# Attention over sixteen images on one core: q and k placed in unit 8, one Newton step in each of three units, and pieces of step 1 at other places

## The chip, the core and the metric

The kernel runs on one core of a Trainium2 chip. A core has four engines that compute, each with an instruction stream of its own: TensorE (PE in the profile; PEld is its loading of weights), VectorE (DVE), ScalarE (ACT) and GpSimd (POOL). SyncE (SP) issues the DMAs here. The engines wait for one another through semaphores. The metric is the device time of one execution in microseconds, lower is better. A run's time is that of a whole execution; the median of several runs is compared.

## The reference

Sixteen images of 32 x 32 tokens with 512 channels each go through one attention layer with a residual:

```python
xn = silu(group_norm(x, gn_scale, gn_offset))      # 32 groups of 16 channels, per image
q, k, v = split(xn @ w_qkv, 3)                     # 8 heads of 64
sim = (q * 64 ** -0.5) @ k.T                       # 1024 x 1024 per head
out = softmax(sim) @ v
result = out @ w_out + b_out + x
```

All of it is float32. The kernel gets there with pairs of float16 numbers, a high part and a low part (the rest), so a product becomes three matmuls: high by high, high by low, low by high.

## The kernel before

**Steps and units.** The attention of an image `b` is four steps of 16 units, one step for each pair of heads. A unit `v = 16 * s + u` holds 256 keys by 512 queries of one head: score matmuls into a bank of `ST`, exponentials of them, and, two units later, their products with `V` summed in `PV`. A place is written (step, unit). `step(b, s, ...)` exists once for each engine, with the same loops; what an engine does in a unit stands in that order in its own function. No scheduler moves anything: tables of (step, unit) at the top of the file say where the smaller pieces go. Two images are one round of a loop; image 0's steps 0 and 1 are ahead of the loop, the last ones behind it.

**TensorE** (`step`, `scores`, `times_v`, `side`, `turns`, `maxima`): in each unit the scores (L1318, L1319) and the weighted values of the unit two before (L1348). Even units also have the matmuls of the next pair for row maxima (L1218: first head into `TP`, second into `ST`) and the first half of a "side job" in the bank `SD` (L1203); odd units have its second half. A side job makes q or k of the next pair ("qk"), an output block of the image before ("out", units 4 to 11 of steps 0 and 1) or v of the next image (steps 2 and 3). `TURNS` says in which units it transposes: in (0,1), (0,5), (0,7) and (0,9) the four blocks of the next image's x, from the one tile `x_in` (L1276).

**ScalarE**: in each unit two exponentials of the scores, to `P32` (L740) and to `Ph` (L743); then, if the unit has one, the copy of a side job ("qk" at L697, "v" at L702; "out" has none), a transposed block (L712), and `silu_z` (L724) and `silu_tanh` (L731). An exponential waits until VectorE and GpSimd have read the same `P32` buffer of two units before.

**VectorE**: its half of `Pl = P32 - Ph` (`low_probs`, L976), the row maxima (L919 for the first head, L926 for the second), the rest of the side jobs (L864, L869, L876), sums of the weighted values every fourth unit (L984 to L986), statistics of the next image, and `gated` (L962), which multiplies z by tanh + 1.

**GpSimd**: its half of `Pl` (L620), the scaling of outputs (L630, every fourth unit), and for the next image the deviations, `newton` (L568 to L575: three Newton steps for one over the root), `coefficients` (L581 to L592), then for each of eight pieces the high part of the normalised x (`high_xn`, L603) and one unit later the low part (`low_xn`, L597). `add_bias` (L608) adds the bias to a block of the residual. Ahead of low parts and biases it waits until VectorE has done `low_probs` of the unit before.

**SyncE** runs through the same units, but holds at nothing except the waits ahead of its DMAs; they are issued in that order. `load_x(b + 1, i)` (L415) loads block i of the next image into `x_in` as soon as TensorE has transposed block i - 1. `place` (L448, L451) copies q and k of the next pair from `QK` to the layouts `QK1` and `QK2` that the scores use: six DMAs, after the last of the pair's side jobs has been drained (`cnt.mark["qk"]`, the job of unit 2). `store` (L437) waits for VectorE to have drained an output block, `load_res` (L421) fetches the next residual block when the store from its buffer has landed, `place_shift` (L457, L461) carries the shifts of the softmax.

Who waits for the copies of `place`: TensorE at the first scores of the next step, and ScalarE and VectorE ahead of the next "qk" job, unit 13, which overwrites `QK`.

The tables that the change touches, as they were:

```python
AGGREGATE_AT, NEWTON_AT = (0, 14), (1, 5)
Z_AT = [(1, 8), (1, 10), (1, 12), (1, 14), (2, 2), (2, 4), (2, 8), (2, 10)]
TANH_AT = [(1, 9), (1, 11), (1, 12), (2, 0), (2, 2), (2, 6), (2, 8), (2, 10)]
GATE_AT = [(1, 11), (1, 13), (1, 15), (2, 1), (2, 3), (2, 7), (2, 9), (2, 11)]
LATE_BIAS_AT = {(1, 0): 4, (1, 4): 5, (1, 8): 6, (1, 10): 7}
```

Of the kernel before, what the change touches and what calls it, by code (L numbers as in the profile page):

```python
# [31 lines left out]
NEWTON = 3  # L32
# [123 lines left out]

BN_AT = {(0, 7): (0, 2), (0, 9): (4, 6), (0, 11): (1, 3), (0, 12): (5,), (0, 13): (7,)}
DEVIATION_AT = (1, 2)
AGGREGATE_AT, NEWTON_AT = (0, 14), (1, 5)
Z_AT = [(1, 8), (1, 10), (1, 12), (1, 14), (2, 2), (2, 4), (2, 8), (2, 10)]  # L160
TANH_AT = [(1, 9), (1, 11), (1, 12), (2, 0), (2, 2), (2, 6), (2, 8), (2, 10)]
GATE_AT = [(1, 11), (1, 13), (1, 15), (2, 1), (2, 3), (2, 7), (2, 9), (2, 11)]
BIAS_AT = {(3, 4): 0, (3, 6): 1, (3, 10): 2, (3, 12): 3}
LATE_BIAS_AT = {(1, 0): 4, (1, 4): 5, (1, 8): 6, (1, 10): 7}


def halves_at(step, u):
# [69 lines left out]
def conv_attention(nc, x, gamma, beta, w_qkv, w_out, b_out, out):  # L237
# [4 lines left out]
    with ctx:  # L242
# [154 lines left out]
        def _(sp):  # L397
# [72 lines left out]
            def step(b, s, cnt, first=False, last=False):  # L470
                for u in range(16):
                    for use in unit_part(s, u, last):
                        cnt.passed(use)
                    if u % 2 == 0:
                        for use in unit_job(s, u, first, last):
                            cnt.passed(use)
                    if s == 0 and not last:
                        if u in (1, 5, 7):
                            load_x(b + 1, (1, 5, 7).index(u) + 1)
                    if s == 0 and u == 12:  # L480
                        move_v(b)
                    if s == 1 and u == 0 and not first:
                        load_res(b - 1, 7)
                    if s == 2 and u == 4:
                        for t in range(0 if last else 4):
                            load_res(b, t)
                    if last and s in (1, 2) and u == 2:
                        load_end(s - 1)
                    if u == 5 and not (last and s == 3):
                        place((s + 1) % 4, cnt)  # L490
                    if s == 3 and u == 14 and not isinstance(b, int):
                        load_x(b + 2, 0)
                    for pair, qb in unit_shift(s, u, last):
                        if qb == 7:
                            place_shift(b, pair, 1)
                    for pair, qb in unit_shift(s, u - 2, last):
                        if qb == 3:
                            place_shift(b, pair, 0)
                    if u % 2 == 1:
                        for use in unit_job(s, u, first, last):  # L500
                            if use[0] == "out":
                                store(b - 1, use[1], cnt.side)
                                if 1 <= use[1] <= 3:
                                    load_res(b - 1, use[1] + 3)
# [10 lines left out]
            with nc.Fori(0, B // 2 - 1, engines=[sp.engine], hint_back_edge=True) as two:  # L515
                b, now = two * 2, cnt.later(two * 2)
# [22 lines left out]
        def _(pool):  # L539
# [20 lines left out]
                pool.wait_ge(dev_step, 2 * image + 2)  # L560
                nc.gpsimd.tensor_tensor(vd, dev2, mv[:, :, 1], ALU.add).then_inc(dev_ready, 1)

            def newton(image):

                n = 4 * NEWTON * (image - 1)
                pool.wait_ge(guess_ready, image + 1)
                for i in range(0, 4 * NEWTON, 4):
                    nc.gpsimd.tensor_tensor(nt[:, 0, :], root, root, ALU.mult).then_inc(newton_step, 1)  # L568
                    pool.wait_ge(newton_step, n + i + 1)
                    nc.gpsimd.tensor_tensor(nt[:, 1, :], nt[:, 0, :], half_v, ALU.mult).then_inc(newton_step, 1)  # L570
# [64 lines left out]
            def step(b, s, par, first=False, last=False):  # L635
                for u in range(16):
# [4 lines left out]
                        normalise(b, v // 4 - 1)  # L641
                    if (s, u) == DEVIATION_AT and not last:
                        deviations(b + 1, TOPS_TO_MEAN + Count.PER_IMAGE["top"] * b)
                    if (s, u) == NEWTON_AT and not last:
                        newton(b + 1)
                        coefficients(b + 1)
                    high, low = halves_at(s, u)
                    if (low and not last) or ((s, u) in BIAS_AT and not last) or ((s, u) in LATE_BIAS_AT and not first):
# [10 lines left out]
                    if (s, u) in LATE_BIAS_AT and not first:  # L659
                        add_bias(b - 1, LATE_BIAS_AT[s, u])  # L660

# [6 lines left out]
            with nc.Fori(0, B // 2 - 1, engines=[pool.engine], hint_back_edge=True) as two:  # L668
                b = two * 2
# [819 lines left out]
```

## Time and profile before

| what | value |
|---|---|
| median of 3 runs | 3549.29 us (3547.53 to 3552.13) |
| profiled execution: time, span | 3555.4 us, 3553.7 us |
| mean granted TensorE clock | 0.994 |
| TensorE busy | 3437.8 us (97% of the span) |
| VectorE, ScalarE, GpSimd busy | 2910.8, 2710.1, 2068.3 us |
| DMA queue of SyncE | 239.94 MB, 25.9% of 16 engines' span |

The span reaches from the first to the last instruction; the time of the execution has a little around it. "Busy" is the time in which an engine has at least one instruction at work. In the lines of the trace a name ahead of `<-` is the tile that is written, those behind it are read, and a bracket says how long the engine was idle before and who released it.

### The profile page before, as it was taken

To read this page: it belongs to the slowest core of one execution; us is meant where nothing else is said; L and a number is where in the kernel's file an instruction comes from. 1 tells how busy PE (TensorE), PEld (TensorE's weight loads), DVE (VectorE), ACT (ScalarE), POOL (GpSimd) and SP (SyncE) were. 2 spreads that over 40 slices of the span, in tenths; PEclk is the share of its full clock that TensorE was granted. 3 is DMA by queue.
4 is the path that set the end of the run, shared out by engine and by line. 5 is a ranking of instruction groups with operands and counts; after the bars stand their busy time and mean duration, and the time that the engine had idled before them with its cause. 6 is when DMAs were issued, how large, how long until landed. Compare 5 with 4: busy or idle time off the path is not lost.

```text
span 3553.7 us, 90056 instructions
## 1 busy us (share of the span) xinstructions
PE 3437.8 (97%) x31822; PEld 1894.5 (53%) x31822; DVE 2910.8 (82%) x3949; ACT 2710.1 (76%) x2883; POOL 2068.3 (58%) x1998
## 2 busy tenths in 40 slices
PE   5899999999999999999999999999999999999998
PEld 2455555555555555555555555555555555555554
DVE  8787878878788787887878878787887878888777
ACT  3687877878778787787877878787787877878776
POOL 1464655647556474664747556475564756646556
PEclk8999999999999999999999999999999999999999
DMA  2213313232132222323122131321322213232231
GB/s 99 71 37 78 88 31 103 54 87 65 37 101 54 83 66 53 84 57 96 51 74 82 42 101 43 96 71 37 101 53 83 66 45 92 53 93 57 51 93 40
DMA packets 180060, 245.79 MB, mean 69 GB/s; under 512 B 51488, under 2 KB 84256, under 8 KB 179616
## 3 DMA queue, kind: packets, MB, share of 16 engines
q1 hardware_dynamic: 179616, 239.94, 25.9%
q8 instruction: 271, 4.44, 0.6%
q14 instruction: 173, 1.42, 0.1%
HBM read 88.35 MB, written 33.82 MB: 34 GB/s over the span
## 4 chain that ended last, share of the span: by engine, by line
PE 61%; issue 13%; POOL 9%; DVE 5%; ACT 4%; DMA 4%; SPq 3%; POOLq 0%; DVEq 0%; ACTq 0%
PE SD L1203 24%; PE PV L1348 13%; PE ST L1318 8%; PE ST L1319 8%; PE TP L1218 5%; POOL Pl L620 5%; DMA x_in<-in_x 2%; SPq L448 2%; PE ST L1276 1%; PE ST L1283 1%; ACT Ph L743 1%; ACT P L740 1%; SPq L451 1%; DVE Pl L976 1%; POOL O L630 1%
## 5 line engine op out<-in xcount | busy, mean ns | idle before, releaser
L620 POOL TENSOR_TENSOR Pl<-P,Ph 128x512 f16<-128x512 f32 x1024 | 1334.8, 1304 | 1175.7 <-ACT Ph L743 1169.5
L740 ACT ACTIVATE P<-ST,cns 128x1024 f32<-128x1024 f32 x1024 | 1140.8, 1114 | 733.2 <-PE ST L1319 680.5
L743 ACT ACTIVATE Ph<-ST,cns 128x1024 f16<-128x1024 f32 x1024 | 1133.9, 1107 | 0.0
L976 DVE TENSOR_TENSOR Pl<-P,Ph 128x512 f16<-128x512 f32 x1024 | 864.5, 844 | 74.5 <-ACT Ph L743 69.7
L1348 PEld LDWEIGHTS PV<-V,Ph 128*128 128x128 f16 x10240 | 760.6, 97 | 264.0 <-issue 118.1
L1348 PE MATMUL PV<-V,Ph 128*128 128x129 f16 (+2 forms) x10240 | 864.0, 210 | 10.1 <-DVE pv_sum L986 3.8
L1348 PE MATMUL PV<-V,Pl 128*128 128x65 f16 x8192 | 832.6, 192 | 3.0 <-issue 3.0
L1318 PE MATMUL ST<-QK 128*128 128x512 f16 x2048 | 776.6, 379 | 15.8 <-ACT Ph L743 9.7
L1319 PE MATMUL ST<-QK 128*128 128x512 f16 x2048 | 776.3, 379 | 0.0
L1348 PEld LDWEIGHTS PV<-V,Pl 128*128 128x128 f16 x8192 | 721.8, 98 | 65.0 <-issue 0.5
L1203 PE MATMUL SD<-X,wq 128*128 128x512 f16 x3036 | 740.9, 380 | 14.6 <-DVE wq L1092 9.2
L926 DVE TENSOR_REDUCE mx<-ST 128x1 f32<-128x1024 f32 x512 | 623.4, 1218 | 22.4 <-PE ST L1218 20.9
L919 DVE TENSOR_REDUCE mx<-TP 128x1 f32<-128x1024 f32 x512 | 620.4, 1212 | 0.0
L1203 PEld LDWEIGHTS SD<-X,wq 128*128 128x128 f16 x3036 | 278.5, 98 | 337.5 <-issue 26.8
L1203 PE MATMUL SD<-wq,X 128*128 128x512 f16 x1488 | 362.6, 380 | 5.6 <-DVE wq L1092 3.3
L1203 PE MATMUL SD<-wo,OT 128*128 128x512 f16 x1440 | 352.0, 381 | 0.0
L1218 PE MATMUL TP<-QK 64*128 64x512 f16 x1024 | 316.8, 389 | 22.1 <-ACT Ph L743 13.3
L1318 PEld LDWEIGHTS ST<-QK 128*128 128x128 f16 x2048 | 201.4, 98 | 220.6 <-ACT Ph L743 39.9
L1218 PE MATMUL ST<-QK 64*128 64x512 f16 x1024 | 317.4, 390 | 0.0
L864 DVE SCALAR_TENSOR_TENSOR QK<-SD,sc,QK 128x512 f16<-128x512 f32 x253 | 189.6, 749 | 143.1 <-ACT QK L697 119.3
L1319 PEld LDWEIGHTS ST<-QK 128*128 128x128 f16 x2048 | 199.6, 97 | 171.3 <-issue 0.3
L630 POOL TENSOR_TENSOR O<-pv_sum,den 128x256 f32<-128x256 f32 x256 | 240.1, 938 | 1.5 <-DVE pv_sum L986 1.5
(135 smaller groups left out, 2763.3 us busy)
## 6 DMA issues: line engine op xcount, KB each, us to landing
QK<-QK SPq DMA_DIRECT2D x384, 256.0 KB, 4.7
x_in<-in_x SPq DMA_DIRECT2D x61, 512.0 KB, 3.8
res<-in_x SPq DMA_DIRECT2D x120, 256.0 KB, 3.7
out<-res SPq DMA_DIRECT2D x120, 256.0 KB, 3.0
V<-V SPq DMA_DIRECT2D x16, 1040.0 KB, 6.5
QK<-shift_rows SPq DMA_DIRECT2D x256, 64.0 KB, 2.9
V<-in_L_conv_w_qkv SPq DMA_DIRECT2D x4, 768.0 KB, 10.4
shift_rows<-ms SPq DMA_DIRECT2D x128, 2.0 KB, 3.2
```

Source lines behind the costliest of these rows:

```text
L620: nc.gpsimd.tensor_tensor(Pl[:, v % 4, HALF:], P32[:, v % 2, HALF:], Ph[:, v % 4, HALF:], ALU.subtract).then_inc(lo_pool, 1)
L630: nc.gpsimd.tensor_tensor(O32[:, pair % 2, 4 * q:4 * q + 4, rows_of(hh)], pv_sum[:, half % 2], den[:, half % 2, :].unsqueeze(2).to_broadca ...
L740: nc.scalar.activation(P32[:, v % 2, :], ST[:, slot, :], ACT.Exp, scale=cns[:, 0:1])
L743: nc.scalar.activation(Ph[:, v % 4, :], ST[:, slot, :], ACT.Exp, scale=cns[:, 0:1]).then_inc(exp_done, 1)
L919: nc.vector.reduce_max(mx[:, 0, qb:qb + 1], TP[:], AX.X).then_inc(top_drained, 1)
L926: nc.vector.reduce_max(mx[:, 1, qb:qb + 1], ST[:, slot], AX.X).then_inc(top_read, 1)
L976: nc.vector.tensor_tensor(Pl[:, v % 4, 0:HALF], P32[:, v % 2, 0:HALF], Ph[:, v % 4, 0:HALF], ALU.subtract).then_inc(lo_dve, 1)
L1203: ins = nc.tensor.matmul(bank, stationary(i, c), moving(j, c), start=(c == 0 and i + j == 0), stop=(c == CC - 1 and i == 1))
L1218: ins = nc.tensor.matmul(bank[:, bass.ts(kh, HALF)], QK[r, q_hi, block], QK[r, k_hi, bass.ts(kh, HALF)], start=True, stop=True)
L1318: nc.tensor.matmul(dst, QK1[:, at, 1, kb], QK1[:, at, 0, bass.ts(q, HALF)], start=True, stop=False)
L1319: ins = nc.tensor.matmul(dst, QK2[:, at, 1, kb], QK2[:, at, 0, bass.ts(q, HALF)], start=False, stop=True)
L1348: ins = nc.tensor.matmul(PV[:, cols], stationary, moving, start=kb == qb == n == 0, stop=kb == TB - 1, skip_group_check=True)
```

## The change

The diff moves work in time and leaves every computation as it was. `place` stands in unit 8 of each step instead of unit 5. `newton` runs one of its three steps for each call, in (1,4), (1,5) and (1,6), and `coefficients` follows the last. The eight pieces of z, tanh and gating and four bias additions have other places.

```diff
-AGGREGATE_AT, NEWTON_AT = (0, 14), (1, 5)
-Z_AT = [(1, 8), (1, 10), (1, 12), (1, 14), (2, 2), (2, 4), (2, 8), (2, 10)]
-TANH_AT = [(1, 9), (1, 11), (1, 12), (2, 0), (2, 2), (2, 6), (2, 8), (2, 10)]
-GATE_AT = [(1, 11), (1, 13), (1, 15), (2, 1), (2, 3), (2, 7), (2, 9), (2, 11)]
+AGGREGATE_AT = (0, 14)
+NEWTON_AT = [(1, 4), (1, 5), (1, 6)]
+Z_AT = [(1, 7), (1, 8), (1, 10), (1, 12), (2, 0), (2, 4), (2, 8), (2, 10)]
+TANH_AT = [(1, 8), (1, 9), (1, 11), (1, 14), (2, 2), (2, 6), (2, 8), (2, 10)]
+GATE_AT = [(1, 9), (1, 11), (1, 13), (1, 15), (2, 3), (2, 7), (2, 9), (2, 11)]
-LATE_BIAS_AT = {(1, 0): 4, (1, 4): 5, (1, 8): 6, (1, 10): 7}
+LATE_BIAS_AT = {(0, 14): 4, (1, 0): 5, (1, 2): 6, (1, 8): 7}
...
-                    if u == 5 and not (last and s == 3):
+                    if u == 8 and not (last and s == 3):
                         place((s + 1) % 4, cnt)
...
-            def newton(image):
+            def newton(image, step):
...
-                for i in range(0, 4 * NEWTON, 4):
+                for i in (4 * step,):
...
-                    if (s, u) == NEWTON_AT and not last:
-                        newton(b + 1)
+                    if (s, u) in NEWTON_AT and not last:
+                        newton(b + 1, NEWTON_AT.index((s, u)))
+                    if (s, u) == NEWTON_AT[-1] and not last:
                         coefficients(b + 1)
```

The order on three engines, before and then in the changed kernel, in which lines from `place` on are one to two numbers later. SyncE in the loop, step 0, units 5 to 7 of an image (`x_in` is loaded for block 2 and block 3, `out<-res` stores an output block, `res` is the residual):

```order
L415 DMA x_in<-in_x 128x2x512
L443 REGISTER_ALU
L448 DMA QK<-QK 64x2x1024 [waits side_drained]
L448 DMA QK<-QK 64x2x1024 x3
L451 DMA QK<-QK 64x2x1024 x2
L234 REGISTER_ALU
L437 DMA out<-res 128x512 [waits side_drained]
L234 REGISTER_ALU
L415 ISA [waits xt_filled]
L415 DMA x_in<-in_x 128x2x512
```

```order
L438 DMA out<-res 128x512 [waits side_drained]
L235 REGISTER_ALU
L416 ISA [waits xt_filled]
L416 DMA x_in<-in_x 128x2x512
L235 REGISTER_ALU
L438 DMA out<-res 128x512 [waits side_drained]
L235 REGISTER_ALU
L422 ISA [waits stored0]
L422 DMA res<-in_x 128x512
L444 REGISTER_ALU
L449 DMA QK<-QK 64x2x1024 [waits side_drained]
L449 DMA QK<-QK 64x2x1024 x3
```

The six copies from `QK` stood between the loads of blocks 2 and 3. Now (second piece, which begins right behind the load of block 2) they stand behind the load of block 3, the stores of output blocks 0 and 1 and a residual load.

GpSimd in step 1, units 4 to 6 (shown in image 0, whose rows have no address arithmetic between; `nt` and `gn` hold the Newton steps, `Pl` is the subtraction L620):

```order
L620 TENSOR_TENSOR Pl<-P,Ph 128x512 [waits pv_done,exp_done] x2
L568 TENSOR_TENSOR nt<-gn 128x4 [waits guess_ready]
L570 TENSOR_TENSOR nt<-nt,gn 128x4 [waits newton_step]
L572 TENSOR_TENSOR nt<-gn,nt 128x4 [waits newton_step]
L575 TENSOR_TENSOR gn<-gn,nt 128x4 [waits newton_step]
L568 TENSOR_TENSOR nt<-gn 128x4 [waits newton_step]
L570 TENSOR_TENSOR nt<-nt,gn 128x4 [waits newton_step]
L572 TENSOR_TENSOR nt<-gn,nt 128x4 [waits newton_step]
L575 TENSOR_TENSOR gn<-gn,nt 128x4 [waits newton_step]
L568 TENSOR_TENSOR nt<-gn 128x4 [waits newton_step]
L570 TENSOR_TENSOR nt<-nt,gn 128x4 [waits newton_step]
L572 TENSOR_TENSOR nt<-gn,nt 128x4 [waits newton_step]
```

```order
L621 TENSOR_TENSOR Pl<-P,Ph 128x512 [waits pv_done,exp_done]
L569 TENSOR_TENSOR nt<-gn 128x4 [waits guess_ready]
L571 TENSOR_TENSOR nt<-nt,gn 128x4 [waits newton_step]
L573 TENSOR_TENSOR nt<-gn,nt 128x4 [waits newton_step]
L576 TENSOR_TENSOR gn<-gn,nt 128x4 [waits newton_step]
L621 TENSOR_TENSOR Pl<-P,Ph 128x512 [waits pv_done,exp_done,newton_step]
L569 TENSOR_TENSOR nt<-gn 128x4 [waits guess_ready]
L571 TENSOR_TENSOR nt<-nt,gn 128x4 [waits newton_step]
L573 TENSOR_TENSOR nt<-gn,nt 128x4 [waits newton_step]
L576 TENSOR_TENSOR gn<-gn,nt 128x4 [waits newton_step]
L621 TENSOR_TENSOR Pl<-P,Ph 128x512 [waits pv_done,exp_done,newton_step]
L569 TENSOR_TENSOR nt<-gn 128x4 [waits guess_ready]
```

The three Newton steps stood in a row behind two subtractions; now a subtraction stands between each two.

ScalarE in step 1, units 7 to 10 (`P` and `Ph` are the exponentials, `z` and `th` the pieces of silu, `ms` a shift):

```order
L740 ACTIVATE P<-ST,cns 128x1024 [waits lo_pool,lo_dve,scores_ready]
L743 ACTIVATE Ph<-ST,cns 128x1024 [waits pv_done]
L740 ACTIVATE P<-ST,cns 128x1024 [waits lo_pool,lo_dve,scores_ready]
L743 ACTIVATE Ph<-ST,cns 128x1024 [waits pv_done]
L724 ACTIVATE z<-X,gn 128x512 [waits xn_lo,coef_ready]
L740 ACTIVATE P<-ST,cns 128x1024 [waits lo_pool,lo_dve,scores_ready]
L743 ACTIVATE Ph<-ST,cns 128x1024 [waits pv_done]
L731 ACTIVATE th<-X,gn 128x512 [waits xn_lo]
L740 ACTIVATE P<-ST,cns 128x1024 [waits lo_pool,lo_dve,scores_ready]
L743 ACTIVATE Ph<-ST,cns 128x1024 [waits pv_done]
L750 ACTIVATE ms<-mx,cns 128x2x4 [waits top_drained]
L724 ACTIVATE z<-X,gn 128x512 [waits xn_lo,coef_ready]
```

```order
L742 ACTIVATE P<-ST,cns 128x1024 [waits lo_pool,lo_dve,scores_ready]
L745 ACTIVATE Ph<-ST,cns 128x1024 [waits pv_done]
L726 ACTIVATE z<-X,gn 128x512 [waits xn_lo,coef_ready]
L742 ACTIVATE P<-ST,cns 128x1024 [waits lo_pool,lo_dve,scores_ready]
L745 ACTIVATE Ph<-ST,cns 128x1024 [waits pv_done]
L726 ACTIVATE z<-X,gn 128x512 [waits xn_lo,coef_ready]
L733 ACTIVATE th<-X,gn 128x512 [waits xn_lo]
L742 ACTIVATE P<-ST,cns 128x1024 [waits lo_pool,lo_dve,scores_ready]
L745 ACTIVATE Ph<-ST,cns 128x1024 [waits pv_done]
L733 ACTIVATE th<-X,gn 128x512 [waits xn_lo]
L742 ACTIVATE P<-ST,cns 128x1024 [waits lo_pool,lo_dve,scores_ready]
L745 ACTIVATE Ph<-ST,cns 128x1024 [waits pv_done]
```

Two z and two tanh now stand behind the exponentials of units 7, 8 and 9, where one z and one tanh stood behind those of units 8 and 9.

## Rows read from the trace of the kernel before

**Rows 1.** the page, part 1: engine, busy us (share of the span), instructions
```profile
PE 3437.8 (97%) x31822; PEld 1894.5 (53%) x31822; DVE 2910.8 (82%) x3949; ACT 2710.1 (76%) x2883; POOL 2068.3 (58%) x1998
```

**Rows 2.** waits, waiting line <- releaser: us, times, longest
```profile
ACT P L740 <- POOL Pl L620: 39.0, 15, 3.2
...
PE ST L1276 <- DMA x_in<-in_x: 24.9, 16, 4.3
```

**Rows 3.** unit (0,7), sum over images 1 to 14: us, engines busy
```profile
sum 52.37, PE 52.37 PEld 36.28 DVE 52.37 ACT 37.47 POOL 33.49; mean PE 3.74 PEld 2.59 DVE 3.74 ACT 2.68 POOL 2.39
```

**Rows 4.** unit (0,9), image 1 and sum: us, busy (x), PEclk, DMA share
```profile
339.69:347.98 8.29, 5.60 (x37) 3.47 (x36) 2.70 (x4) 3.14 (x3) 2.55 (x2) 0.79 0.28 98
...
sum 78.05, PE 58.40 PEld 36.80 DVE 37.92 ACT 43.51 POOL 35.69; mean PE 4.17 PEld 2.63 DVE 2.71 ACT 3.11 POOL 2.55
```

**Rows 5.** units (1,6), (1,8): image 6 and sum; (1,14): sum
```profile
1469.41:1472.93 3.52, 3.52 (x37) 1.74 (x35) 3.23 (x7) 2.44 (x3) 2.74 (x14) 1.00 0.98 242
...
sum 49.32, PE 49.32 PEld 24.46 DVE 45.29 ACT 34.15 POOL 38.36; mean PE 3.52 PEld 1.75 DVE 3.24 ACT 2.44 POOL 2.74
...
1475.79:1479.97 4.18, 3.59 (x37) 1.75 (x35) 2.82 (x4) 4.18 (x5) 3.56 (x4) 1.00 0.18 67
...
sum 58.43, PE 50.30 PEld 24.53 DVE 40.06 ACT 58.43 POOL 49.73; mean PE 3.59 PEld 1.75 DVE 2.86 ACT 4.17 POOL 3.55
...
sum 54.79, PE 52.77 PEld 25.33 DVE 47.25 ACT 48.87 POOL 33.97; mean PE 3.77 PEld 1.81 DVE 3.37 ACT 3.49 POOL 2.43
```

**Rows 6.** timeline of SyncE, image 6, (0,6) to (0,8): start, us, line
```profile
1414.88 4.23 SPq L448 DMA_DIRECT2D QK<-QK  x4
1419.15 2.30 SPq L451 DMA_DIRECT2D QK<-QK  x2
...
1422.37 0.73 SPq L415 DMA_DIRECT2D x_in<-in_x  x1
```

**Rows 7.** timeline of TensorE, image 6: the transposes of (0,7) and (0,9)
```profile
1419.15 1.04 PE L1276 MATMUL ST<-ident,x_in 128*128 128x128 f32 x8
...
1427.52 1.06 PE L1276 MATMUL ST<-ident,x_in 128*128 128x128 f32 x8 [0.94 <-DMA x_in<-in_x]
```

**Rows 8.** the page, part 6: DMA issues, KB each, median us to landing
```profile
QK<-QK SPq DMA_DIRECT2D x384, 256.0 KB, 4.7
x_in<-in_x SPq DMA_DIRECT2D x61, 512.0 KB, 3.8
```

**Rows 9.** timeline of GpSimd, image 6, units (1,4) to (1,7)
```profile
1465.61 1.27 POOL L608 TENSOR_TENSOR res<-res,bias 128x512 f32<-128x512 f32 x1 [1.25 <-DVE Pl L976]
...
1468.40 0.20 POOL L568 TENSOR_TENSOR nt<-gn 128x4 f32<-128x4 f32 x1
...
1471.85 0.20 POOL L575 TENSOR_TENSOR gn<-gn,nt 128x4 f32<-128x4 f32 x1
...
1473.88 2.28 POOL L620 TENSOR_TENSOR Pl<-P,Ph 128x512 f16<-128x512 f32 x2
```

**Rows 10.** timeline of ScalarE, image 6, units (1,7) to (1,14)
```profile
1475.15 1.11 ACT L740 ACTIVATE P<-ST,cns 128x1024 f32<-128x1024 f32 x1 [2.56 <-POOL Pl L620]
...
1493.00 0.81 ACT L724 ACTIVATE z<-X,gn 128x512 f32<-128x512 f32 x1 [0.59 <-POOL X L597]
...
1496.42 0.68 ACT L697 ACTIVATE QK<-SD,sc 128x512 f16<-128x512 f32 x1
```

**Rows 11.** timeline of VectorE, image 6, units (1,13) to (2,1)
```profile
1493.44 1.64 DVE L962 SCALAR_TENSOR_TENSOR z<-th,z 128x512 f32<-128x512 f32 x1
1495.00 1.21 DVE L919 TENSOR_REDUCE mx<-TP 128x1 f32<-128x1024 f32 x1
...
1497.42 0.75 DVE L864 SCALAR_TENSOR_TENSOR QK<-SD,sc,QK 128x512 f16<-128x512 f32 x1 [0.54 <-ACT QK L697]
...
1508.34 0.69 DVE L962 SCALAR_TENSOR_TENSOR z<-th,z 128x512 f32<-128x512 f32 x1
```

**Rows 12.** timeline of TensorE, image 6, unit (1,8)
```profile
1477.40 0.40 PE L1218 MATMUL TP<-QK 64*128 64x512 f16 x1 [0.59 <-ACT Ph L743]
```

## The prediction

> **What bounds the kernel now.** I read the page's busy times first: TensorE is busy 3437.8 of 3553.7 us, every other engine well under that [rows 1]. So only time in which TensorE stands still, or is clocked down, can be given back. The list of waits says which of those 116 us the edits touch: 24.9 us of TensorE waiting for the tile x_in from DMA and, on ScalarE, 39.0 us in 15 waits for GpSimd's subtraction L620, one in each image that has a successor [rows 2]. Next I cut the trace into units at TensorE's first score matmul; (0,9) is unit 9 of step 0, and times inside a unit count from its start. A unit that is longer than another of the same content holds a stall. Three places stand out, in all of images 1 to 14.
>
> (0,9): scores, half a side job, eight transposes of x_in, weighted values. (0,7) does the same work in 52.37 us over 14 images, 3.74 each [rows 3]; (0,9) takes 78.05 [rows 4], **25.7 us** more. That is more than the wait itself, because the longest waits cost clock too: in image 1 the unit took 8.29 us at a mean granted clock of 0.79, so part of it ran at 1.2 and not 2.4 GHz [rows 4].
>
> (1,8): 58.43 us over 14 images against 49.32 for (1,6), which has the same content: **9.1 us**. (1,14): 54.79 against the same 49.32: **5.5 us** [rows 5].
>
> **The change, part by part.**
>
> *Placing q and k in unit 8.* In image 6 SyncE spends 4.23 + 2.30 = 6.5 us issuing the six copies L448 and L451, then issues a store, and only at 1422.37 the load of block 3 [rows 6], although TensorE had emptied x_in at 1420.19 (the transposes that begin at 1419.15 take 1.04) [rows 7]. The transposes of (0,9) start at 1427.52 after 0.94 us idle, so TensorE wanted them at 1426.58 [rows 7]. The load took 5.2 us from its issue, against a median of 3.8 over all such loads [rows 8]: it is late by the queue (2.2 us) and by the copies still in flight (1.4 us). With the copies behind it the load is issued at about 1420.4 and, at 3.8 us, lands at 1424.2, 2.4 us before TensorE wants it; even at 5.2 us it lands at 1425.6, in time. Ahead of it in the queue now stands the store of output block 0, which waits for VectorE in unit 6 and so is through before the transposes of unit 7. The gain is bounded by 0, if what delays the load is other traffic, and by 25.7. I take 25.7, since image 6's slow load fits under the cover too.
>
> What moves behind: in step 0 the copies now wait for the store of output 1 (VectorE, unit 8) and for a residual load, in step 1 for the store of output 5. I put their start at 1.8 us into unit 8, an estimate from these waits; they need 6.5 us to issue and 4.7 to land [rows 6, 8], so they are in place some 13 us after the start of unit 8. Who waits for that is ScalarE's QK copy of unit 13, which in image 6 ran at 1496.42 [rows 10], 20.6 us after (1,8) began at 1475.79 [rows 5]; about 19.5 when the two stalls are gone. Cover 6.5 us, price 0. In steps 2 and 3 SyncE has nothing to issue between units 5 and 8, so there the copies go out when they did.
>
> *One Newton step in each of units 4, 5, 6.* Now GpSimd starts the Newton steps at 1468.40 and is done with the coefficients at 1473.88, when the two overdue subtractions L620 start [rows 9]; ScalarE's exponential stood 2.56 us for the first of them, until 1475.15 [rows 10]. That is what lengthens (1,8). Three steps take 1471.85 + 0.20 - 1468.40 = 3.65 us, 1.2 each, the coefficients 1.8 [rows 9]. Split, unit 4 takes a step where the bias addition L608 stood (1465.61 to 1466.88, after 1.25 us idle [rows 9]). It waits for VectorE's guess, which in VectorE's order comes ahead of the subtraction that this addition had waited for, so the step is over before the addition was. Unit 5 takes the second step in GpSimd's idle time. Unit 6 keeps a step and the coefficients, 3.0 us, behind the subtraction of unit 5's probabilities. That one starts when their exponentials end, about 3.1 us into unit 5 (scores 1.0, two exponentials 2.1), which is 1469.7, as unit 5 ends at 1469.41 [rows 5] and lasts 2.86; it is done at 1471, and the exponential of unit 7 needs that one only. Steps and coefficients end at 1474.0, the next subtraction at 1475.2; it is wanted when the scores of unit 8 are there, 1.0 us into it (1477.40 less 0.59 of idle is 1476.81 [rows 12]). Cover 1.6 us, so all 9.1 us go. If instructions on GpSimd collide with VectorE's and eat the cover, 4 us of the 9.1 stay, as much as 0.3 us an image.
>
> *Bias additions.* Each takes 1.27 us [rows 9] and moves to an earlier unit: block 4 to (0,14), 5 to (1,0), 6 to (1,2), 7 to (1,8), where one stood before. GpSimd is busy 33.49 of 52.37 us in (0,7) [rows 3] and has no other extra piece in step 0. An addition can make the next subtraction up to 1.27 us late; ScalarE wants that one two units on. Their residual loads are issued by (0,12) and (1,0). Price 0; without this cover, 1.27 us less a unit's slack, which is the kind of stall (1,8) now has.
>
> *z, tanh, gating.* Eight pieces as before, most of them one to three units earlier. In (1,14) TensorE waits for VectorE's QK subtraction L864, which stood 0.54 us [rows 11] for ScalarE's copy at 1496.42 [rows 10]. ScalarE was late because (1,12) held z, at 1493.00 after a wait for GpSimd, and then a tanh ahead of the exponentials of unit 13 [rows 10]. Now (1,12) holds z alone, those start some 0.6 us earlier, and L864 follows its own engine. The bounds are 0 and 5.5; I take 5.5, since 0.6 is more than the 0.39 us that the unit is too long.
>
> What is new: (1,7) to (1,9) hold z, z, tanh, tanh, 3.2 us beside three pairs of exponentials of 2.1, so 9.5 us in 2.86 + 3.52 + 2.86 = 9.24. And the first gating moves to (1,9), one unit behind its tanh and not two: in (1,8) ScalarE ends it at 1.0 + 2.1 + 0.8 + 0.8 = 4.7 us, 1.2 us into (1,9), and VectorE waits. A gating beside a busy GpSimd took 1.64 us, one alone 0.69; the maximum L919 behind it takes 1.21 [rows 11]. So the maximum is done between 3.1 and 4.05 us, that is 0.2 to 1.2 us into (1,10), where TensorE wants its bank at about 1.0 [rows 12], the sums and a drained bank soon after. That makes 0 to 0.4 us an image at (1,10) and, by the same chain behind the gating of (1,15), 0 to 0.3 at (2,0). I take 0.15 in all, nearer to the row without company, as GpSimd's own subtraction is nearly over when the first gating starts: 14 x 0.15 = 2.1 us lost.
>
> The Trainium skill, "SBUF — State Buffer", section "SBUF: two separate sides", says that VectorE with two SBUF inputs and GpSimd take their shared port for a whole instruction while the other stands still. It speaks against packing gatings and GpSimd pieces closer; the 1.64 and 0.69 us agree with it. The second rival is what it would make here.
>
> **Sum.** 25.7 + 9.1 + 5.5 - 2.1 = 38.2 us. The profiled execution took 3555.4 us (span 3553.7), 6.1 above the median of 3549.3; against its own time the sum gives 3517.2, against the median 3511.1. The waits of (0,9) scatter between images and so perhaps between runs; I round up to **3512 us**.
>
> **Rivals.** 1. The load of block 3 stays late, because stores and other loads make it slow and not the copies. For it: image 1's 8.29 us. Against: the load of block 2, issued ahead of the copies, makes no (0,7) long. Half of the stall kept gives 3525, all of it 3538. 2. VectorE falls behind: four gatings, one in every second unit, each at 1.64 us, cost 0.4 at (1,10), 0.3 at (1,14) and 0.3 at (2,0), 14 us over 14 images: 3549.3 - 40.3 + 14 = 3523. For it: a gating beside GpSimd is the usual case in the rows. Against: the kernel before has five in such a row and a late ScalarE besides. 3. Slower than before: the copies of unit 8 land after ScalarE's copy of unit 13 wants them. They would have to last 19.5 us and not 13; from there each us costs one in 28 steps (0 and 1 of 14 images). To end slower by over 0.2% it takes 38 + 7 = 45 us, 1.6 us of lateness each; 2 us give 3567. No row shows copies near 19 us.
>
> **Numbers.** Forecast 0.70, load stays late 0.07, VectorE behind 0.19, copies late 0.04. The range is 3505 (nothing lost, a little more won in images 0 and 15) to 3526, which takes in the second rival and half of the first. A measurement here tells about 0.2%, 7 us, from no change: faster 0.92; same 0.04, where the load stays late and VectorE falls behind as well; slower 0.04.
>
> **What would show it.** (0,9) at 3.74 us and a granted clock of 1.00, with TensorE's wait for x_in left only at the start; (1,8) and (1,14) at 3.52; ScalarE's waits for GpSimd's L620 gone; (1,10) and (2,0) longer by 0.1 us at most. It would be wrong with (0,9) still long although its load is issued early, or with a new wait for the copies in units 13 and 14.

## The result and the profile after

The changed kernel takes **3512.81 us** (median of 4 runs, 3511.27 to 3513.93) against 3550.71 us (median of 4, 3547.53 to 3556.14) for the kernel before: a ratio of 0.9891, with a 95% interval of 0.9874 to 0.9909, that is 37.9 us less. The forecast was 3512 us. The profiled execution took 3513.93 us, its span is 3512.2, 41.5 less than the span before.

The page of the changed kernel, part 1 (engine, busy us and share, instructions), answers to [rows 1]:

```profile
PE 3428.5 (98%) x31822; PEld 1892.8 (54%) x31822; DVE 2906.5 (83%) x3949; ACT 2713.4 (77%) x2883; POOL 2068.8 (59%) x1998
```

TensorE still does the same work; its idle time went from 116 to 84 us. The list of waits (waiting line <- releaser: us, times, longest) answers to [rows 2]:

```profile
DVE z L964 <- ACT th L733: 25.1, 44, 0.7
...
PE ST L1320 <- DMA QK<-shift_rows: 5.1, 8, 1.8
...
PE ST L1278 <- DMA x_in<-in_x: 4.6, 1, 4.6
...
ACT P L742 <- POOL Pl L621: 0.7, 1, 0.7
```

TensorE's wait for x_in is down from 16 times to one, at the start of the program, and ScalarE's 39.0 us for GpSimd's subtraction are 0.7. VectorE's waits for a tanh, up to 0.7 us each, grew from 13.8 us in 29 waits to 25.1 in 44; whether that holds up anybody is seen below.

Units summed over images 1 to 14, in this order: (0,9), its image 1 first, (1,8), (1,14), (1,10), (0,3). Columns as in [rows 3, 4]; a line of an image has us, then busy us of PE, PEld, DVE, ACT, POOL, PEclk, DMA share, GB/s:

```profile
336.83:340.57 3.74, 3.74 (x37) 2.59 (x36) 2.70 (x4) 2.67 (x3) 1.88 (x2) 1.00 0.82 188
...
sum 52.37, PE 52.37 PEld 36.29 DVE 37.89 ACT 37.46 POOL 26.28; mean PE 3.74 PEld 2.59 DVE 2.71 ACT 2.68 POOL 1.88
...
sum 49.33, PE 49.33 PEld 24.46 DVE 35.26 ACT 48.70 POOL 45.39; mean PE 3.52 PEld 1.75 DVE 2.52 ACT 3.48 POOL 3.24
...
sum 49.36, PE 49.36 PEld 24.52 DVE 48.48 ACT 46.96 POOL 34.58; mean PE 3.53 PEld 1.75 DVE 3.46 ACT 3.35 POOL 2.47
...
sum 49.38, PE 49.38 PEld 24.50 DVE 48.42 ACT 46.55 POOL 35.13; mean PE 3.53 PEld 1.75 DVE 3.46 ACT 3.33 POOL 2.51
...
sum 57.02, PE 53.72 PEld 36.83 DVE 37.31 ACT 41.82 POOL 34.53; mean PE 3.84 PEld 2.63 DVE 2.67 ACT 2.99 POOL 2.47
```

(0,9) is at 52.37, the same as (0,7) in [rows 3]; in image 1 it takes 3.74 us at full clock, where it was 8.29 at 0.79. (1,8) and (1,14) are at the 49.3 of (1,6). (1,10), where a loss was feared, has none, nor has (2,0), which went from 52.55 to 51.89 us over the same images. What stands out now is (0,3): 57.02 against the 52.37 that it has when nothing holds it up (experiment 6), 4.65 us. It was long before as well (54.82 us over the same images).

How the three stalls went, in image 6. First TensorE and SyncE, (0,6) to (0,9) (start, us, line):

```profile
1399.68 0.38 SPq L416 DMA_DIRECT2D x_in<-in_x  x1
...
1403.12 3.84 SPq L449 DMA_DIRECT2D QK<-QK  x4
1407.00 2.29 SPq L452 DMA_DIRECT2D QK<-QK  x2
...
1405.74 1.04 PE L1278 MATMUL ST<-ident,x_in 128*128 128x128 f32 x8
```

The load of block 3 is issued ahead of the copies and lands 3.57 us later, at 1403.25; the transposes want it at 1405.74 and have no idle time before them. (0,8) began at 1401.35, so the copies start 1.77 us into it.

Next GpSimd in (1,4) to (1,7), and ScalarE's exponential of unit 7 (a bracket is idle time <- releaser):

```profile
1443.11 0.67 POOL L569 TENSOR_TENSOR nt<-gn 128x4 f32<-128x4 f32 x1 [0.56 <-DVE gn L944]
...
1444.83 1.63 POOL L621 TENSOR_TENSOR Pl<-P,Ph 128x512 f16<-128x512 f32 x1 [0.22 <-POOL gn L576]
1446.43 0.19 POOL L569 TENSOR_TENSOR nt<-gn 128x4 f32<-128x4 f32 x1
...
1448.00 1.16 POOL L621 TENSOR_TENSOR Pl<-P,Ph 128x512 f16<-128x512 f32 x1 [0.55 <-ACT Ph L745]
...
1452.19 1.11 ACT L742 ACTIVATE P<-ST,cns 128x1024 f32<-128x1024 f32 x1 [1.40 <-PE ST L1321]
```

A subtraction now stands behind the Newton step of unit 4 and behind that of unit 5, and the exponential waits for TensorE's scores, not for GpSimd as in [rows 10]. Last VectorE, the first gating in (1,9) and the maximum behind it, and the QK subtraction of (1,14):

```profile
1458.60 0.86 DVE L964 SCALAR_TENSOR_TENSOR z<-th,z 128x512 f32<-128x512 f32 x1 [0.71 <-ACT th L733]
1459.38 1.21 DVE L921 TENSOR_REDUCE mx<-TP 128x1 f32<-128x1024 f32 x1
...
1474.36 0.75 DVE L866 SCALAR_TENSOR_TENSOR QK<-SD,sc,QK 128x512 f16<-128x512 f32 x1
```

VectorE does stand 0.71 us for the tanh, but the gating takes 0.86 and the maximum ends at 1460.59, 0.22 us into (1,10); TensorE's next matmuls into its bank start at 1461.33 without idle time. L866 no longer waits for ScalarE's copy, as L864 did in [rows 11].

### The profile page after: what moved, and what is told of

The parts are those of the page before. It is cut to its first block, busy times and chain, and to the rows that moved or that the text cites. A ratio compares the mean times of both kernels' runs of the same rounds, so it can differ in the third digit from the quotient of the medians.

```text
span 3512.2 us, 90049 instructions
## 1 busy us (share of the span) xinstructions
PE 3428.5 (98%) x31822; PEld 1892.8 (54%) x31822; DVE 2906.5 (83%) x3949; ACT 2713.4 (77%) x2883; POOL 2068.8 (59%) x1998
## 4 chain that ended last, share of the span: by engine, by line
PE 92%; DVE 3%; DMA 2%; ACT 2%; issue 1%; SPq 0%; POOL 0%; DVEq 0%; ACTq 0%
PE SD L1205 36%; PE PV L1350 21%; PE ST L1320 12%; PE ST L1321 12%; PE TP L1220 8%; PE ST L1278 2%; PE ST L1285 1%; DMA shift_rows<-ms 1%; DMA QK<-shift_rows 1%; ACT Ph L745 1%; DVE pv_sum L988 1%; ACT P L742 1%; PE SD L1267 0%; DVE wq L1094 0%; DVE mx L928 0%
## 5 line engine op out<-in xcount | busy, mean ns | idle before, releaser
L866 DVE SCALAR_TENSOR_TENSOR QK<-SD,sc,QK 128x512 f16<-128x512 f32 x253 | 189.6, 750 | 131.7 <-ACT QK L699 106.3
```

## The experiments

Each time below is a median, with the range of its runs behind it; then comes the ratio to the kernel before on the same chip, with its 95% interval. That took 3551.48 us beside the placing alone, all but the placing, the old places of z, tanh and gating, and the first run with the row first; 3550.29 beside the old bias places, the row in the changed kernel, unit 6 and unit 11; 3553.20 beside the bias alone, the split alone, the changed kernel once more and the second run with the row first. A "long" unit is one whose sum over images 1 to 14 is above that of a unit with the same work and no stall, and the number is the difference.

**1. The placing alone, and all but the placing.** The kernel before with unit 8, and the changed kernel with unit 5:

```diff
-                    if u == 5 and not (last and s == 3):
+                    if u == 8 and not (last and s == 3):
```

> Only the six copies of q and k move to unit 8; Newton, bias, z, tanh and gating stay as in the kernel before. Theory (three separate stalls, each with its own edit): (0,9) falls to 3.74 us in images 1 to 14, (1,8) stays at 4.17 and (1,14) at 3.91; time 3550.7 - 25.7 = 3525 us. Rival (the load of block 3 is late from other traffic, and the other edits gave the room): (0,9) stays above 4.5 us, time over 3540.

> The changed kernel with the copies back in unit 5. Theory: (0,9) is long again by about 25 us over 14 images, (1,8) and (1,14) stay at 3.52; time 3512.8 + 25 = 3538 us. If the edits help one another, the time lies under 3530 or over 3545.

The placing alone: 3529.83 us (3527.42 to 3531.81), 0.9934 (0.9917 to 0.9951). All but the placing: 3535.37 (3530.32 to 3540.98), 0.9955 (0.9938 to 0.9973). The gains, 21.7 and 16.1 us, add up to 37.8; the whole change gave 37.9. Sums of (0,9) and (1,8) with the placing alone, then of (0,9) and (0,7) with all but it:

```profile
sum 52.37, PE 52.37 PEld 36.29 DVE 37.94 ACT 37.45 POOL 26.29; mean PE 3.74 PEld 2.59 DVE 2.71 ACT 2.68 POOL 1.88
...
sum 58.49, PE 50.28 PEld 24.53 DVE 40.05 ACT 58.49 POOL 49.80; mean PE 3.59 PEld 1.75 DVE 2.86 ACT 4.18 POOL 3.56
```

```profile
sum 67.99, PE 55.03 PEld 35.12 DVE 37.90 ACT 43.04 POOL 35.31; mean PE 3.93 PEld 2.51 DVE 2.71 ACT 3.07 POOL 2.52
...
sum 55.56, PE 53.14 PEld 35.96 DVE 54.14 ACT 38.86 POOL 36.13; mean PE 3.80 PEld 2.57 DVE 3.87 ACT 2.78 POOL 2.58
```

The placing cures (0,9) and leaves (1,8), and (1,14) with 54.84, as they were in [rows 5]; the rest does the opposite, with 49.31 and 49.30 in those two. With the copies in unit 5 the wait comes back, 15.6 us in this execution and 25.7 in that of [rows 4]: its size scatters, its cause does not. Here (0,7) is long too, by 3.2 us: in images 1, 5, 7 and 9 the load of block 2, which goes out right ahead of the copies, took 5.3 to 5.4 us, where the other images have 3.3 to 4.1 and the changed kernel 3.2 to 3.5 in every one. So the copies behind it are the likely cause; why in these four images alone is open.

**2. The old places of z, tanh and gating**, the rest as changed:

```diff
-Z_AT = [(1, 7), (1, 8), (1, 10), (1, 12), (2, 0), (2, 4), (2, 8), (2, 10)]
-TANH_AT = [(1, 8), (1, 9), (1, 11), (1, 14), (2, 2), (2, 6), (2, 8), (2, 10)]
-GATE_AT = [(1, 9), (1, 11), (1, 13), (1, 15), (2, 3), (2, 7), (2, 9), (2, 11)]
+Z_AT = [(1, 8), (1, 10), (1, 12), (1, 14), (2, 2), (2, 4), (2, 8), (2, 10)]
+TANH_AT = [(1, 9), (1, 11), (1, 12), (2, 0), (2, 2), (2, 6), (2, 8), (2, 10)]
+GATE_AT = [(1, 11), (1, 13), (1, 15), (2, 1), (2, 3), (2, 7), (2, 9), (2, 11)]
```

> The changed kernel with z, tanh and gating back at their old places; copies, Newton steps and bias additions as changed. Theory: (1,8) stays at 3.52 (Newton split is enough), (1,14) is 3.91 again, as z and tanh stand together in (1,12); time 3512.8 + 5.5 = 3518 us. Rival (the stall at (1,14) was an echo of the one at (1,8)): (1,14) at 3.52, time 3513.

3517.10 us (3516.00 to 3519.10), 0.9901 (0.9881 to 0.9920). The sum of (1,14):

```profile
sum 52.93, PE 51.79 PEld 25.27 DVE 45.45 ACT 46.99 POOL 32.14; mean PE 3.70 PEld 1.80 DVE 3.25 ACT 3.36 POOL 2.30
```

(1,14) is long by 3.6 us and not by the 5.5 of the kernel before; (1,8) is not long. So on top of the rest of the change these moves are worth 3.6 us, and 1.9 of the 5.5 come from that rest. These moves alone, in the kernel before, were not run.

**3. The old places of the bias additions**, the rest as changed:

```diff
-LATE_BIAS_AT = {(0, 14): 4, (1, 0): 5, (1, 2): 6, (1, 8): 7}
+LATE_BIAS_AT = {(1, 0): 4, (1, 4): 5, (1, 8): 6, (1, 10): 7}
```

> The changed kernel with the four bias additions at their old places ((1,0), (1,4), (1,8), (1,10)). By the prediction (the moved additions cost and bring nothing) the time is that of the changed kernel, 3513 us, and no unit is longer. Rival (they are part of the gain): in (1,10) the addition stands behind the first low part, the next low part comes some 0.8 us later, z in (1,12) and with it ScalarE's copy of unit 13 too, and (1,14) is 0.4 to 0.9 us longer in 14 images: 3519 to 3526.

3524.14 us (3521.01 to 3525.50), 0.9924 (0.9907 to 0.9940). That is the rival's time: (1,14) is long by 12.9 us, 0.9 an image and more than twice what it was in the kernel before. Its sum, and around it in image 6 (unit (1,13) begins at 1474.68, (1,14) at 1477.55) GpSimd, ScalarE, VectorE and TensorE; last, the same subtraction of VectorE in the changed kernel:

```profile
sum 62.22, PE 51.25 PEld 24.52 DVE 62.22 ACT 62.22 POOL 41.56; mean PE 3.66 PEld 1.75 DVE 4.44 ACT 4.44 POOL 2.97
...
1468.60 1.72 POOL L609 TENSOR_TENSOR res<-res,bias 128x512 f32<-128x512 f32 x1
...
1474.99 1.14 POOL L598 TENSOR_TENSOR X<-z,X 128x512 f16<-128x512 f32 x1
...
1476.17 0.81 ACT L726 ACTIVATE z<-X,gn 128x512 f32<-128x512 f32 x1 [1.83 <-POOL X L598]
...
1475.06 1.62 DVE L978 TENSOR_TENSOR Pl<-P,Ph 128x512 f16<-128x512 f32 x1
...
1478.17 1.21 DVE L921 TENSOR_REDUCE mx<-TP 128x1 f32<-128x1024 f32 x1
...
1479.44 0.40 PE L1220 MATMUL TP<-QK 64*128 64x512 f16 x1 [0.87 <-DVE mx L921]
```

```profile
1470.22 0.73 DVE L978 TENSOR_TENSOR Pl<-P,Ph 128x512 f16<-128x512 f32 x1
```

The addition in (1,10) stands ahead of all that GpSimd still owes, and GpSimd does not catch up until 1477.7. So a low part comes late, ScalarE stands 1.83 us for it (0.48 in the changed kernel), and VectorE's subtraction runs beside GpSimd and takes 1.62 us, where the one in the same place of the changed kernel takes 0.73. The maximum is late by both, and TensorE waits 0.87 us for it. That of the four additions it is the one in (1,10) is read from this order, not from a run of its own. The Trainium skill, "SBUF — State Buffer", section "SBUF: two separate sides", says that of VectorE with two SBUF inputs and GpSimd the one that starts first keeps the shared port for its whole instruction, and the other waits. The rows agree: GpSimd began 0.07 us earlier and ended at 1476.13, and VectorE's subtraction ended 0.55 us after that. In the changed kernel GpSimd's low part had begun 0.98 us before the subtraction, at 1469.24, and ended at 1470.40; the subtraction ended 0.55 us after that, too.

**4. What made (1,8) long: the Newton steps in a row, or the bias addition in front of them?** Three kernels: the changed one with the three steps and the coefficients in one row in (1,5); the kernel before with nothing changed but the places of the bias additions; the kernel before with nothing changed but the split of the Newton steps.

```diff
-                    if (s, u) in NEWTON_AT and not last:
-                        newton(b + 1, NEWTON_AT.index((s, u)))
-                    if (s, u) == NEWTON_AT[-1] and not last:
+                    if (s, u) == (1, 5) and not last:
+                        for i in range(NEWTON):
+                            newton(b + 1, i)
                         coefficients(b + 1)
```

> The changed kernel with the three Newton steps and the coefficients in one row again, in (1,5). By the prediction (the row of 5.5 us is what lengthens (1,8)) (1,8) is about 4.1 us again and the time 3512.8 + 9 = 3522. Rival (the bias addition that stood in (1,4) made the row late, and without it the row ends 2 us earlier, so that the subtraction ScalarE wants in unit 7 is over at 11.1 us after the start of (1,4) and wanted at 11.0): (1,8) at 3.52, time 3513.

```diff
-LATE_BIAS_AT = {(1, 0): 4, (1, 4): 5, (1, 8): 6, (1, 10): 7}
+LATE_BIAS_AT = {(0, 14): 4, (1, 0): 5, (1, 2): 6, (1, 8): 7}
```

> The kernel before with the four bias additions alone at their new places. By the prediction (the additions bring nothing, the row of Newton steps lengthens (1,8)): (1,8) stays at 4.17 us, time as before. Rival (the addition in (1,4) makes the row late, as the run with the Newton steps in one row and the new bias places says): (1,8) falls from 9.1 us of excess to about 2, and (1,14), with no addition in (1,10), to under 5.5: 3550 - 7 to 9 = about 3542 us.

```diff
-AGGREGATE_AT, NEWTON_AT = (0, 14), (1, 5)
+AGGREGATE_AT = (0, 14)
+NEWTON_AT = [(1, 4), (1, 5), (1, 6)]
...
-                    if (s, u) == NEWTON_AT and not last:
-                        newton(b + 1)
+                    if (s, u) in NEWTON_AT and not last:
+                        newton(b + 1, NEWTON_AT.index((s, u)))
+                    if (s, u) == NEWTON_AT[-1] and not last:
                         coefficients(b + 1)
```

> The kernel before with the three Newton steps in units 4, 5 and 6 as the one edit. By the prediction (1,8) falls to 3.52 us and the time by 9.1, to about 3541 us; (1,14) keeps its 5.5 us. Rival (the step in (1,4) and the addition there together make the row as late as it was): (1,8) keeps more than half of its excess, 3546 us or more.

The row in the changed kernel: 3516.40 us (3512.70 to 3517.23), 0.9902 (0.9886 to 0.9919). The bias alone: 3546.49 (3537.22 to 3548.56), 0.9974 (0.9963 to 0.9984). The split alone: 3544.45 (3540.13 to 3547.34), 0.9974 (0.9963 to 0.9986). Sums of (1,8): the row in the changed kernel, with ScalarE's exponential of unit 7 in image 6; the bias alone, with its sum of (1,14), the start of the row, the two overdue subtractions and the same exponential; the split alone, with the same exponential:

```profile
sum 51.50, PE 51.24 PEld 23.18 DVE 31.22 ACT 51.50 POOL 42.77; mean PE 3.66 PEld 1.66 DVE 2.23 ACT 3.68 POOL 3.05
...
1454.43 1.11 ACT L742 ACTIVATE P<-ST,cns 128x1024 f32<-128x1024 f32 x1 [2.00 <-POOL Pl L621]
```

```profile
sum 51.80, PE 50.29 PEld 24.53 DVE 37.72 ACT 50.99 POOL 43.09; mean PE 3.59 PEld 1.75 DVE 2.69 ACT 3.64 POOL 3.08
...
sum 53.03, PE 51.78 PEld 25.25 DVE 45.47 ACT 47.11 POOL 32.20; mean PE 3.70 PEld 1.80 DVE 3.25 ACT 3.37 POOL 2.30
...
1458.00 0.65 POOL L568 TENSOR_TENSOR nt<-gn 128x4 f32<-128x4 f32 x1
...
1464.06 2.27 POOL L620 TENSOR_TENSOR Pl<-P,Ph 128x512 f16<-128x512 f32 x2
...
1465.33 1.11 ACT L740 ACTIVATE P<-ST,cns 128x1024 f32<-128x1024 f32 x1 [2.13 <-POOL Pl L620]
```

```profile
sum 49.28, PE 49.28 PEld 24.44 DVE 39.88 ACT 38.89 POOL 49.28; mean PE 3.52 PEld 1.75 DVE 2.85 ACT 2.78 POOL 3.52
...
1460.73 1.11 ACT L742 ACTIVATE P<-ST,cns 128x1024 f32<-128x1024 f32 x1 [1.40 <-PE ST L1321]
```

Counted from the start of (1,7), the exponential begins at 2.22 us in the kernel before, at 1.80 with the bias alone (1465.33 less 1463.53) and at 1.07 with the split (1460.73 less 1459.66, and as much in the changed kernel). (1,8) is long by 9.1, 2.5 and 0 us. So there were two causes, one behind the other: with the old places of the additions the row starts about 1.0 us later (1.85 us into (1,5), against 0.85), behind the one in (1,4), and the row stood ahead of a subtraction that was wanted. With the new places the row costs 2.2 to 2.5 us; without the row the old places cost nothing there. That of the four additions it is the one in (1,4) is read from GpSimd's order, not from a run of its own. The two edits overlap: alone, the bias takes away 6.6 and the split 9.1 of the same 9.1. (1,14) is long by 3.7 us with the bias alone and keeps its 5.5 with the split alone.

**5. How much cover the copies have**: the placing in unit 6 and in unit 11.

```diff
-                    if u == 8 and not (last and s == 3):
+                    if u == 6 and not (last and s == 3):
```

> The changed kernel with the copies of q and k in unit 6: behind the store of output 0, still ahead of the load of x block 3. Theory (the load of block 3 is late by as much as the copies are ahead of it): the copies start about 1.7 us later than in unit 5, so (0,9) is 1.7 us longer still than with the copies in unit 5: 3512.8 + 25 + 24, about 3560 us. Rival (it is the copies' traffic alone that slows the load): about 3538, as with unit 5.

```diff
-                    if u == 8 and not (last and s == 3):
+                    if u == 11 and not (last and s == 3):
```

> The changed kernel with the copies in unit 11, behind output store 2 and a residual load in step 0, behind output store 6 in step 1: they start about 8 us later than in unit 8. By the prediction's cover of 6.5 us they are then 1.6 us late for ScalarE's copy of unit 13, in 28 steps: 45 us, 3558 us, the stall in (0,14) and (1,14). Rival (by the changed kernel's own rows the copies are there 8.5 to 9 us ahead): no stall in unit 14, 3513 to 3516 us.

Unit 6: 3544.56 us (3541.39 to 3552.42), 0.9982 (0.9970 to 0.9993). The sum of (0,9), and SyncE in image 6 (here (0,5) begins at 1399.27):

```profile
sum 86.55, PE 59.73 PEld 37.58 DVE 37.91 ACT 44.01 POOL 35.72; mean PE 4.27 PEld 2.68 DVE 2.71 ACT 3.14 POOL 2.55
...
1405.24 3.33 SPq L449 DMA_DIRECT2D QK<-QK  x4
1408.61 2.31 SPq L452 DMA_DIRECT2D QK<-QK  x2
1411.18 0.40 SPq L416 DMA_DIRECT2D x_in<-in_x  x1
```

(0,9) is long by 34.2 us, 8.5 more than in the kernel before, and it eats most of what the rest of the change gave. The time lies between what the two theories gave: less what the kernel before took beside each, unit 6 costs 10.4 us more than unit 5 (all but the placing), where the first theory had 24 and the rival nothing. The direction is that of a load held in the queue, the size less than half. In image 6 the copies start 2.1 us later than in the kernel before (5.97 us after (0,5) against 1414.88 less 1411.01, 3.87), but the load only 0.55 (11.91 against 11.36): the store stands ahead of the copies now and not between them and the load, and the copies were issued in 5.6 us and not 6.5. Over images 1 to 14 the load goes out 11.91 us after (0,5) on average, 11.16 with all but the placing, and takes as long in both, 5.44 and 5.42 us to landing. So what grew is the wait in the queue and not the transfer.

Unit 11: 3515.79 us (3514.50 to 3517.66), 0.9902 (0.9885 to 0.9919). The sum of (0,14), the wait of ScalarE's QK copy for the copies, and the copies' start in image 6 ((0,8) begins at 1402.74):

```profile
sum 53.32, PE 50.58 PEld 24.90 DVE 45.71 ACT 42.28 POOL 25.77; mean PE 3.61 PEld 1.78 DVE 3.27 ACT 3.02 POOL 1.84
...
ACT QK L699 <- DMA QK<-QK: 4.6, 7, 1.1
...
1412.65 3.81 SPq L449 DMA_DIRECT2D QK<-QK  x4
```

Only (0,14) grows, by 4.0 us in all; step 1 is unharmed. The copies start 9.91 us into (0,8), 8.14 later than in the changed kernel, and ScalarE's copy stands 0.14 us for them in this image. So unit 8 has a cover of about 8 us there. In the changed kernel itself the last copy of image 6 lands at 1413.24, 11.9 us after the start of (0,8), and ScalarE's copy runs at 1421.60: 8.4 us, and 7.5 in the image with the least.

**6. The wait that is left in (0,3).** In (0,1) SyncE issued the load of x block 1, which waits for TensorE's transposes, ahead of the row of shifts that the scores of (0,4) need. The row first (`place_shift` of half 1), and beside it the changed kernel once more, on the same chip:

```diff
-                        if u in (1, 5, 7):
+                        if u in (5, 7):
                             load_x(b + 1, (1, 5, 7).index(u) + 1)
...
                         if qb == 7:
                             place_shift(b, pair, 1)
+                            if s == 0 and not last:
+                                load_x(b + 1, 1)
```

> The changed kernel with one more edit: in (0,1) the row of shifts for the second half is sent ahead of the load of x block 1 and not behind it. In the changed kernel (0,3) is longer than 3.74 us in ten of 14 images, 4.7 us in all, and the trace names the shift rows. Theory: the row goes out about 1.2 us earlier, the wait goes, (0,3) at 3.74; x block 1 is loaded about 5 us later, which (0,5) does not feel; time 3512.8 - 4.5 = 3508 us. Rival: the load of x then comes late for (0,5), or the wait at (0,3) is not the queue's: 3513 or more.

> The changed kernel itself, beside the next one on the same chip: 3513 us, (0,3) long by 3 to 5 us in all.

> The changed kernel with the row of shifts ahead of the load of x block 1, beside the changed kernel on the same chip: 5 to 7 us below it, about 3506 us, (0,3) at 3.74 us, image 0 shorter by about 4 us.

The row first: 3505.84 us (3504.95 to 3508.12), 0.9869 (0.9850 to 0.9888), and again 3507.08 (3506.60 to 3508.78), 0.9865 (0.9848 to 0.9881). The changed kernel beside the second: 3514.35 (3511.02 to 3514.75), 0.9883 (0.9866 to 0.9899). The ranges of the last two don't meet; 7.3 us, 0.2%, are won. Their profiled executions differ by 5.5 us in span: (0,3) was long by 4.8 us and is no more, image 0 is 2.4 us shorter, and the start took 1.6 longer. SyncE in image 4 of the changed kernel, and TensorE at (0,4); then the sum of (0,3) with the row first, and SyncE in image 4:

```profile
949.85 0.39 SPq L416 DMA_DIRECT2D x_in<-in_x  x1
950.29 0.46 SPq L458 DMA_DIRECT2D shift_rows<-ms  x1
955.08 2.46 SPq L462 DMA_DIRECT2D QK<-shift_rows  x2
...
959.64 0.38 PE L1320 MATMUL ST<-QK 128*128 128x512 f16 x1 [0.41 <-DMA QK<-shift_rows]
```

```profile
sum 52.37, PE 52.37 PEld 36.28 DVE 33.14 ACT 37.46 POOL 30.59; mean PE 3.74 PEld 2.59 DVE 2.37 ACT 2.68 POOL 2.19
...
943.92 0.36 SPq L458 DMA_DIRECT2D shift_rows<-ms  x1
946.94 1.09 SPq L462 DMA_DIRECT2D QK<-shift_rows  x2
948.30 0.39 SPq L416 DMA_DIRECT2D x_in<-in_x  x1
```

Behind the load the row of 2 KB takes 4.8 us to come back (950.29 to 955.08), ahead of it 3.0; over images 1 to 14 it is 4.83 and 3.15 on average, and the row also goes out 1.25 us earlier. (0,3) is at 52.37 and 52.38 in the two profiled executions of this order. The load, 512 KB, goes out 3.8 us later and still lands 4.7 us before (0,5), which wants it, begins. The Trainium skill, "DMA: Bandwidth & Descriptors", section "Queues, rings and completion order", says that SyncE has one ring on each DMA engine, whose descriptors are taken in ring order; the 4.8 and 3.0 us agree with it, but would agree with traffic that the two share as well, and no run here tells these apart. This version beats both kernels.

## Why the prediction was right, and where it was not

**(0,9), 25.7 us: right.** The placing alone takes the unit to 3.74 us, the load is issued ahead of the copies and lands 2.5 us before it is wanted (2.4 forecast), and with unit 6 or 5 the wait is back. Over images 1 to 14 the load went out 11.22 us after (0,5) and took 5.62 us before, and 9.35 and 3.56 after: 1.9 us of its lateness were the queue and 2.1 the copies in flight, where the prediction read 2.2 and 1.4 from image 6. The first rival falls: other traffic did not make the load late. What was said against it, that the load ahead of the copies makes no (0,7) long, holds for the kernel before but not for all but the placing, where (0,7) is long by 3.2 us. The size is that of one execution: by the medians the placing alone gives 21.7 us. The execution that the term was read from took 3555.4 us, 4.7 above the median of 3550.71. Against that time the sum gave 3517.2, 3.3 us more than the changed kernel's profiled 3513.9, since the start and the first image won 2.8 us that no term holds; against the median it gave 3511.1, 1.7 us less than the 3512.8 measured. That the forecast comes within 1 us of the time is luck in part: a wait read from an execution longer than most, and terms that were missing, nearly cancel.

**The copies' new place, price 0: right, with the cover set too small.** They start 1.77 us into unit 8 (1.8 forecast) and land 11.9 us after its start in step 0 of image 6 (13 forecast), 10.5 in step 1. The cover is 8.4 us in step 0 and 8.9 in step 1, where the prediction had 6.5, and the run with unit 11 shows about 8. The third rival needed copies of 19.5 us; three units later they cost 4 us, in step 0 alone.

**Newton, 9.1 us: the time right, the cause half right.** With the split the exponential of unit 7 needs a subtraction that is already done, as the prediction put it, coefficients end 4.83 us after (1,6) begins (4.6 forecast), and the next subtraction ends 1.5 us before it is wanted (1.6). But "That is what lengthens (1,8)" was said of the row alone. The row without the old places of the additions costs 2.2 to 2.5 us. The prediction saw that the split step takes the addition's place, and did not price the addition there. In unit 4 the step waits for VectorE's guess, 0.56 us, and is over 3.4 us into the unit, where the addition had ended at 3.85: sooner, as forecast.

**Bias additions, price 0: the step that failed.** Nothing was lost by their moves, as said, but a price of 0 also meant that nothing hung on them, and that is wrong. Alone they take 6.6 us from (1,8) and 1.8 from (1,14); left where they were beside the new places of z and gating they make (1,14) long by 12.9. The sum came out because the same microseconds were booked to the neighbours: the split takes all 9.1 of (1,8) by itself, and the 5.5 of (1,14) were put down to z, tanh and gating, whose new places reach them only together with these moves. That is luck: a price of 0 says that the additions could as well have stayed, and that would have made (1,14) 12.9 us longer. The bound "1.27 us less a unit's slack" was looked for at the new places; at the old ones it was being paid.

**z, tanh, gating, 5.5 us: right in sum.** (1,14) is at 49.36. Put on last, these moves are 3.6 of the 5.5, and the rest is the bias. The give-back of 2.1 us did not come: (1,10) is 0.06 us longer over 14 images than (1,6) in [rows 5], and (2,0) is 0.7 us shorter than before. The first gating took 0.86 us, near the row without company, as taken, and the maximum ended 0.22 us into (1,10), at the low end of the 0.2 to 1.2. The second rival falls, although the two later gatings of image 6 that were looked at (at 1464.38 and 1470.87) do take 1.64 us each: neither (1,14) nor (2,0) is longer for it.

**Not in the sum:** (0,3) went from 2.5 to 4.7 us. The placing alone has 4.1 there, and the bias alone 4.0, with the copies in their old place; the wait scatters from execution to execution. Whether the change added to it is open; that it hangs on the order of the row and the load is shown by the last experiment. So 40.3 us were won at the three places over images 1 to 14, 2.2 lost at (0,3), 0.6 won at other units; 41.5 less in span with the first image and the start.

## What to carry to other kernels

In a queue that issues in order, put what is wanted soonest first, and a transfer that can wait behind it; count the time of issuing, not only of landing. When a stall has an engine's overdue work as its releaser, follow back all that the engine did since it was last idle: the item in front of the wait need not be the only one that made it late. Price a move at the place that it leaves as well as at the one that it goes to, and test edits both alone and left out, since two may take away the same microseconds.

## What the runs showed of the hardware that was not expected

Six copies of 256 KB held SyncE's queue for 5.6 to 6.8 us, differing from image to image in one kernel, and starting them 2.1 us later moved the load behind by only 0.75 us on average. A load of 512 KB took 3.6 us ahead of them and 5.6 behind. A row of 2 KB that takes 3.0 us ahead of such a load takes 4.8 behind it. VectorE's subtraction of 128x512 takes 0.67 us (the median of those in the changed kernel that begin while GpSimd does nothing), and 1.62 where a GpSimd instruction had just begun, and so late work on GpSimd slows VectorE too, before anything waits for it.
